# Cross attention scores contracted in 64-row halves of the array, with the maxima split before they are turned

**Profiler page.** The page is one execution under the profiler, slowest core; times in us unless marked ns, Lnnn a source line. Parts: engine busy times, 40 slices in busy tenths (PEclk is TensorE's granted clock), DMA queues, the critical chain, the costliest instruction groups (busy, mean ns, idle before and its releaser), DMA issues.

```text
span 570.4 us, 8806 instructions; the slowest of 8 cores (565.7 to 570.4 us)
## 1 busy us (share of the span) xinstructions
PE 514.2 (90%) x3209; PEld 350.9 (62%) x3209; DVE 336.5 (59%) x605; ACT 290.4 (51%) x470; POOL 147.2 (26%) x176
## 2 busy tenths in 40 slices
PE   4979888798898866999999999999999998999992
PEld 4857666577666645555556555555556443898881
DVE  3743364443476672897777878878787500533346
ACT  4302555435344120458776677767777697422222
POOL 1411958866565427111001001010000000000003
PEclk9989999799998996999999999999999999999997
DMA  8771564574762616946448182662611140222201
GB/s 233 180 222 35 155 181 124 153 144 110 120 205 85 106 56 127 94 116 120 90 85 133 57 128 60 119 116 67 121 57 56 39 123 0 78 72 56 55 2 60
DMA packets 35080, 59.02 MB, mean 103 GB/s; under 512 B 9929, under 2 KB 20874, under 8 KB 35034
## 3 DMA queue, kind: packets, MB, share of 16 engines
q1 hardware_dynamic: 29418, 48.18, 39.2%
q10 hardware_dynamic: 5616, 10.23, 6.6%
HBM read 49.10 MB, written 9.19 MB: 102 GB/s over the span
## 4 chain that ended last, share of the span: by engine, by line
PE 51%; DVE 4%; DMA 3%; issue 1%; ACT 1%; POOL 0%; ACTq 0%; DVEq 0%; POOLq 0%
PE c_ps_st L1731 12%; PE c_ps_pv L1745 11%; PE c_ps_mx L120 10%; DMA low_scratch<-c_size_col 3%; PE f_ps_u L1201 2%; PE f_ps_y L1221 2%; PE f_ps_u L1202 2%; PE f_ps_y L1224 2%; PE f_ps_g L1202 2%; PE f_ps_g L1201 2%; PE c_ps_mx L125 2%; PE c_ps_mx L72 1%; PE c_ps_mx L74 1%; DVE c_pmax L1861 1%; PE c_ps_mx L73 1%
## 5 line engine op out<-in xcount | busy, mean ns | idle before, releaser
L1830 ACT ACTIVATE c_prob<-c_ps_st 120x800 f32<-120x800 f32 (+1 forms) x192 | 156.6, 838 | 80.5 <-PE c_ps_st L1731 77.0
L1861 DVE TENSOR_REDUCE c_pmax<-c_ps_mx 128x1 f32<-128x480 f32 (+1 forms) x252 | 150.7, 651 | 33.2 <-PE c_ps_mx L120 32.7
L1745 PE MATMUL c_ps_pv<-c_prob,vaug 120*17 120x400 f32 (+1 forms) x768 | 83.2, 505 | 2.3 <-issue 2.3
L981 POOL TENSOR_TENSOR e_cx_l<-e_cx_f,e_cx_h 128x480 fp32r<-128x480 f32 (+1 forms) x48 | 61.2, 1284 | 26.8 <-ACT e_cx_h L752 25.8
L1731 PE MATMUL c_ps_st<-c_qst,kst 128*120 128x400 f32 (+1 forms) x144 | 40.8, 374 | 0.2
L1731 PE MATMUL c_ps_st<-qst,kst 128*120 128x400 f32 (+1 forms) x144 | 40.5, 362 | 0.0
L1731 PEld LDWEIGHTS c_ps_st<-c_qst,kst 128*120 128x120 f32 (+1 forms) x144 | 22.4, 182 | 26.5 <-issue 12.6
L1989 POOL CAST gate_h<-c_stage 128x512 fp32r<-128x512 int32 x12 | 7.3, 612 | 117.8 <-DMA c_stage<-gate 117.8
L120 PE MATMUL c_ps_mx<-kst,c_qst 96*128 96x480 f32 (+3 forms) x108 | 37.5, 399 | 0.1
L1731 PEld LDWEIGHTS c_ps_st<-qst,kst 128*120 128x120 f32 (+1 forms) x144 | 24.2, 182 | 18.0 <-issue 15.3
L752 ACT CAST e_cx_h<-e_cx_f 128x480 fp32r<-128x480 f32 (+1 forms) x36 | 21.4, 599 | 26.0 <-PE e_ps_v L634 26.0
(11 more groups left out here) (223 smaller groups left out, 1073.0 us busy)
## 6 DMA issues: line engine op xcount, KB each, us to landing
e_cx_f<-ctxT SPq DMA_DIRECT2D x32, 240.0 KB, 4.2
kst<-kparts_scratch SPq DMA_DIRECT2D x36, 180.5 KB, 6.4
e_cx_f<-ctxT SPq DMA_DIRECT2D x16, 242.0 KB, 3.9
f_stage<-down SPq DMA_DIRECT2D x14, 256.0 KB, 2.9
c_stage<-gate ACTq DMA_DIRECT2D x13, 256.0 KB, 3.2
c_stage<-up ACTq DMA_DIRECT2D x13, 256.0 KB, 2.9
c_stage<-down ACTq DMA_DIRECT2D x13, 256.0 KB, 2.9
e_stage<-wqkv SPq DMA_DIRECT2D x6, 512.0 KB, 5.9
```

Source lines behind the costliest of these rows:

```text
L981: nc.gpsimd.tensor_tensor(cx_l[:, n % CX, 0:w], cx_f[:, n % CF, 0:w], cx_h[:, n % CX, 0:w].bitcast(F32), ALU.subtract).then_inc(cx_split, 1)
L1745: done = nc.tensor.matmul(ps_pv[32 * c:32 * c + VW, 0:REP * SEQ], vaug[0:KTN[k], b, k, GROUPS * part + c, :], prob[0:KTN[k], s % 2, c, :], ...
L1830: nc.scalar.activation(prob[0:KTN[k], s % 2, 2 * pair:2 * pair + 2, :], ps_st[0:KTN[k], pair, :, 0:REP * SEQ], ACT.Exp).then_inc(exp_done[ ...
L1861: nc.vector.reduce_max(out, scores, AX.X).then_inc(mx_read, 1)
```

**Starting point.**

| what | value |
|---|---|
| device time, median of 3 runs | 573.8 us (572.98 to 574.66) |
| the profiled execution's own time | 572.19 us |
| its span, slowest core (core 0) | 570.4 us |
| spans of the eight cores | 565.7 to 570.4 us |
| PE busy | 514.2 us (90%) |
| DVE busy | 336.5 us (59%) |
| ACT busy | 290.4 us (51%) |
| POOL busy | 147.2 us (26%) |

**Reference program.**

```python
# x: (32, 100, 512), context: (32, 1444, 512); 32 query heads, 8 key and value heads, head size 16
q = (rmsnorm(x, ln_w) @ wq.T).reshape(B, 100, 32, 16)
k = (context @ wk.T).reshape(B, 1444, 8, 16)
v = (context @ wv.T).reshape(B, 1444, 8, 16)
k, v = repeat(k, 4, axis=heads), repeat(v, 4, axis=heads)
scores = einsum('bhqd,bhkd->bhqk', q, k) / sqrt(16)
out = einsum('bhqk,bhkd->bhqd', softmax(scores), v)
x = layernorm(x + out @ wo.T)
```

**Change tried.** Each group now has a half of the array for itself: group 0 lies in rows 0 to 47 and group 1 in rows 64 to 111, both over the same 400 columns. The matmuls that make scores for maxima contract 48 rows of one half, and successive ones alternate between the halves; the transposed scores contract 50 rows, 48 and the two parts of the maxima. The number of matmuls of a step is as before. The last 16 columns of each group still go through a stack with zeros, which ScalarE now fills by two copies a batch element instead of a DMA. The negated maxima are split into their two parts ahead of the transpose, by two operations on 128 x 12 elements; after the transpose one copy is left where a copy and a subtraction stood. They are sent by 8 DMAs a part (6 before). The maxima of the part ahead run 6 steps ahead instead of 5 and are placed in twos. Three of the four rounded copies after each of two transposes of the output stage go from VectorE to ScalarE. GpSimd sets a whole third key stack to one, ahead of its load, and no longer clears the query stacks.

```diff
-COLS = 2 * REP * SEQ
-FULL, REST = divmod(COLS, P)
-PER_PAIR = FULL * UNITS + 1
-MAXIMA = PAIRS * PER_PAIR
+ROW = 64
+COLS = REP * SEQ
+GROUP_FULL, GROUP_REST = divmod(COLS, P)
+FULL, REST = 2 * GROUP_FULL, 2 * GROUP_REST
+PER_PAIR = FULL * UNITS
+MAXIMA = PAIRS * (PER_PAIR + 1)
 UR = CTX // UNITS + 1
 R0 = [0, UR, CTX - UR]
 REST_COLS = (2 * UNITS - 1) * REST
-MROW_DMAS = 2 * (PAIRS + 1)
+MROW_DMAS = 2 * 2 * 2
 KST_DMAS = 2 * TERMS
-QST_DMAS = 2 * TERMS + TERMS
+QST_DMAS = 2 * TERMS
...
-def load_query_stacks(queue, queries, rest_queries, qparts, b, loaded):
+def load_query_stacks(queue, queries, qparts, b, loaded):
 
     for group in range(2):
         for r, kind in enumerate((0, 1, 0)):
-            at = STACK * group + HD * r
+            at = ROW * group + HD * r
             src = qparts[kind, b].rearrange("a (g d i) t -> g d a (i t)", g=2, i=REP)[group]
-            cols = slice(group * REP * SEQ, (group + 1) * REP * SEQ)
-            queue.dma_start(queries[at:at + HD, :, cols].bitcast(F32), src).then_inc(loaded, 16)
-            if group == 1:
-                rest = rest_queries[at:at + HD, :, (UNITS - 1) * REST:UNITS * REST].bitcast(F32)
-                queue.dma_start(rest, src[:, :, REP * SEQ - REST:REP * SEQ]).then_inc(loaded, 16)
-
-
-def load_maxima_rows(queue, queries, part, high, low, loaded):
-
-    for r, (rows, rest) in enumerate((high, low)):
-        to = queries[2 * STACK + r:2 * STACK + r + 1, part * PAIRS:(part + 1) * PAIRS, :].bitcast(F32)
+            queue.dma_start(queries[at:at + HD, :, :].bitcast(F32), src).then_inc(loaded, 16)
+
+
+def copy_rest_queries(nc, queries, rest_queries, copied):
+
+    for group in range(2):
+        rows = slice(ROW * group, ROW * group + STACK)
+        first = (UNITS - 1) * REST + group * GROUP_REST
+        nc.scalar.copy(rest_queries[rows, :, first:first + GROUP_REST], queries[rows, :, GROUP_FULL * P:COLS].bitcast(F32)
+                              ).then_inc(copied, 1)
+
+
+def load_maxima_rows(queue, queries, part, rows, rest, loaded):
+
+    for group in range(2):
+        at = ROW * group + STACK
+        to = queries[at:at + 2, part * PAIRS:(part + 1) * PAIRS, :].bitcast(F32)
         for a in range(PAIRS):
-            queue.dma_start(to[:, a, 0:FULL * P], rows[a * FULL:(a + 1) * FULL, :].bitcast(F32)).then_inc(loaded, 16)
-        queue.dma_start(to[:, :, FULL * P:COLS], rest[:, :].bitcast(F32)).then_inc(loaded, 16)
+            first = (group * PAIRS + a) * 2 * GROUP_FULL
+            queue.dma_start(to[:, a, 0:GROUP_FULL * P], rows[first:first + 2 * GROUP_FULL, :].bitcast(F32)).then_inc(loaded, 16)
+            queue.dma_start(to[:, a, GROUP_FULL * P:COLS], rest[a:a + 1, :, group * GROUP_REST:(group + 1) * GROUP_REST].bitcast(F32)
+                            ).then_inc(loaded, 16)
+
+
+def column(pair, tile):
+
+    group, tile = divmod(tile, GROUP_FULL)
+    return (group * PAIRS + pair) * GROUP_FULL + tile
 
 
 def maximum(n):
 
-    h, rest = divmod(n, MAXIMA)
-    pair, rest = divmod(rest, PER_PAIR)
-    tile, unit = divmod(rest, UNITS)
-    return h, pair, tile, unit
+    h, i = divmod(n, MAXIMA)
+    if i >= PAIRS * PER_PAIR:
+        return h, i - PAIRS * PER_PAIR, FULL, 0
+    pair, i = divmod(i, PER_PAIR)
+    i, group = divmod(i, 2)
+    tile, unit = divmod(i, UNITS)
+    return h, pair, group * GROUP_FULL + tile, unit
 
 
 def scores_to_reduce(nc, out, queries, rest_queries, keys, tile, unit):
 
     if tile < FULL:
-        return nc.tensor.matmul(out[:, 0:UN[unit]], queries[:, tile * P:(tile + 1) * P], keys[:, U0[unit]:U0[unit] + UN[unit]],
+        group, tile = divmod(tile, GROUP_FULL)
+        rows = slice(ROW * group, ROW * group + STACK)
+        return nc.tensor.matmul(out[:, 0:UN[unit]], queries[rows, tile * P:(tile + 1) * P], keys[rows, U0[unit]:U0[unit] + UN[unit]],
                                 start=True, stop=True)
...
+                elif step == "max" and at[0] == MAXIMA // 2:
+                    act.wait_ge(qst0_ready, 1)
+                    act.wait_ge(qst0_in, 16 * QST_DMAS)
+                    copy_rest_queries(nc, qst0, qrest0, qrest0_copied)
...
-        LEAD = 5
+        LEAD = 6
...
-            parts = [now[0:1], now[1:2], now[2:3], now[3:]]
+            parts = [now[0:2], [], now[2:], []]
...
                         sp.wait_ge(st_full[i], KT * (h - SLOTS + 1))
+                elif h > 1:
+                    sp.wait_ge(k_ones[h], 1)
                 load_key_stacks(nc.sync, kst[h % SLOTS], kparts[b], part, kst_in[h % SLOTS])
...
-
-                rows = slice(0, P if b < QB else 2 * STACK)
+                if n % MAXIMA == PAIRS * PER_PAIR and b > 0:
+                    pe.wait_ge(qrest_copied, 2 * b)
+
                 at = part * PAIRS + pair
-                scores_to_reduce(nc, ps_mx[:, bank, :], qst[b % QB][rows, at, :], qrest[b % QB][rows, at, :], kst[h % SLOTS][rows, pair, :],
+                scores_to_reduce(nc, ps_mx[:, bank, :], qst[b % QB][:, at, :], qrest[b % QB][:, at, :], kst[h % SLOTS][:, pair, :],
                                  tile, unit).then_inc(mx_full, 1)
...
             def turn_maxima(h):
-                pe.wait_ge(nmax_done, h)
+                pe.wait_ge(nsplit_done, h)
                 bank = to_bank(("turn", h))
-                nc.tensor.transpose(ps_mx[0:PAIRS * FULL, bank, 0:P], nmax[:, :], ident[:, :])
+                nc.tensor.transpose(ps_mx[0:2 * PAIRS * FULL, bank, 0:P], nsplit[:, :, :, :].rearrange("p g r t -> p (g r t)").bitcast(F32),
+                                    ident[:, :])
                 nc.tensor.transpose(ps_mx[0:PAIRS, bank, P:P + UNITS * REST], prest[:, h % 2, :],
...
                 for group in range(2):
-                    done = nc.tensor.matmul(ps_st[0:KTN[k], pair, group, 0:REP * SEQ], kst[h % SLOTS][:, pair, K0[k]:K0[k] + KTN[k]],
-                                            qst[h // HALVES % QB][:, h % HALVES * PAIRS + pair, group * REP * SEQ:(group + 1) * REP * SEQ],
-                                            start=True, stop=True)
+                    rows = slice(ROW * group, ROW * group + STACK + 2)
+                    done = nc.tensor.matmul(ps_st[0:KTN[k], pair, group, 0:COLS], kst[h % SLOTS][rows, pair, K0[k]:K0[k] + KTN[k]],
+                                            qst[h // HALVES % QB][rows, h % HALVES * PAIRS + pair, :], start=True, stop=True)
                 done.then_inc(st_full[pair], 1)
 
...
+            def rest_queries(b):
+                if b < QB:
+                    act.wait_ge(q_zeroed[b], 1)
+                act.wait_ge(qst_in[b % QB], 16 * QST_DMAS * loads(b, QB))
+                copy_rest_queries(nc, qst[b % QB], qrest[b % QB], qrest_copied)
+
+            def turned_high(step, full, high_done, high):
+                kind, b = step
+                act.wait_ge(full, b + 1)
+                nc.scalar.copy(high, ps_mx[:, bank_of(step), 0:CH * SEQ].rearrange("p (c q) -> p c q", c=CH)).then_inc(high_done, 1)
+
+            def tokens_high(b):
+                if b > 0:
+                    act.wait_ge(proj_full, b)
+                turned_high(("o_turned", b), oT_full, oT_high, oT_h[:, :, :])
+
+            def normed_high(b):
+                if b == 0:
+                    act.wait_ge(q_sent, 2 * 16 * CH)
+                turned_high(("x2_turned", b), x2T_full, x2T_high, x2T_h[:, :, b * SEQ:(b + 1) * SEQ])
+
+            highs = {"o_turned": tokens_high, "x2_turned": normed_high}
+
...
+                if k == 0 and h % HALVES == 1 and h // HALVES + 1 < BATCH:
+                    rest_queries(h // HALVES + 1)
+                for kind, at in step_work(s)[2]:
+                    if kind in ("o_turned", "x2_turned"):
+                        highs[kind](at)
...
-                    nc.vector.tensor_reduce(nmax[:, :].rearrange("p (a t) -> p a t", a=PAIRS), pmax[:, h % 2], AX.X, ALU.max,
-                                            negate=True).then_inc(nmax_done, 1)
+                    nc.vector.tensor_reduce(nmax[:, :], pmax[:, h % 2], AX.X, ALU.max, negate=True).then_inc(nmax_done, 1)
+                    dve.wait_ge(nmax_done, h)
+                    nc.vector.tensor_copy(nsplit[:, :, 0, :], nmax[:, :].rearrange("p (g t) -> p g t", t=GROUP_FULL)).then_inc(nhigh_done, 1)
+                    dve.wait_ge(nhigh_done, h)
+                    nc.vector.tensor_tensor(nsplit[:, :, 1, :], nmax[:, :].rearrange("p (g t) -> p g t", t=GROUP_FULL),
+                                            nsplit[:, :, 0, :].bitcast(F32), ALU.subtract).then_inc(nsplit_done, 1)
...
-                turned = ps_mx[0:PAIRS * FULL, bank, 0:P]
+                turned = ps_mx[0:2 * PAIRS * FULL, bank, 0:P]
                 rest = ps_mx[0:PAIRS, bank, P:P + UNITS * REST].rearrange("p (u c) -> p c u", u=UNITS)
                 dve.wait_ge(m_full, h)
                 if h > 1:
                     dve.wait_ge(mrow_in, 16 * MROW_DMAS * (h - 1))
-                nc.vector.tensor_copy(mrow_h[:, :], turned).then_inc(mhi_done, 1)
```

(83 more changed lines are left out.)

13 lines of the change are left out of this document (7 added, 6 removed).

**After the run.** Run time went up by 2.2%.

The changed kernel takes 587.0 us (median of 4 runs, 583.61 to 590.55) against 574.09 us before: a ratio of 1.0223, 95% interval 1.0188 to 1.0257. It is slower, and outside the range of 530 to 564 us. In each comparison, executions over 1.5% slower than the fastest of the same kernel, in which some cores ran at a lower clock, are left out of the ratio.

A forecast was written before the change was run, and what follows sets the result against it. TensorE was taken to set the pace in cross attention. Overlapping halves would cut 84.5 steps from 2.72 to about 2.39 us, 28 us less, with other stages unchanged: 546 us, range 530 to 564 us.

The forecast's parts named there:

- the encoding stage would stay as it is within 2 us: Encoding stage, and likewise the feed forward part: expected to keep their time within 2 us.
- matmuls in different halves overlap and each couple saves about 0.16 us: Attention steps on TensorE: the second matmul hides behind the first, about 0.16 us a couple, some 0.55 us a step.
- 0.33 us a step over 84.5 steps, 28 us: Cross attention: steps of 2.72 us become about 2.39 us, 28 us less over 84.5 steps.
- VectorE and ScalarE would keep part of the saving: Attention steps: VectorE needs 2.17 us a step, ScalarE 1.92 us and a little more, so not all saving arrives.
- Part 0 of the attention was taken for one like the others: Cross attention: all 84.5 steps counted at the same 0.33 us saving, with no separate term for part 0.
- the strongest way to the other side: Attention halves don't overlap; splits, ScalarE copies, late transfer cost 0.3 us a part, some in encoding: about 577 us; slower 0.06.

**Why the prediction was wrong.**

**The main cause.** The forecast was 546 us after 574 us; the changed kernel took 587.0 us. The scores for maxima are also made in the encoding stage, 36 of them with 48 rows in one half of the array, each alone among matmuls of the whole array. There they overlap with nothing. Each put 0.28 us more between its neighbours, and from about 160 to 179 us on TensorE stood at half clock for 10 to 51 us at a stretch, where before it was 3.4 us: on the slowest core from 182 to 205 us it was busy for 23.00 of 23 us at a clock of 0.50 and did 86 matmuls where the kernel before did 109. The first exponential came at 262.8 instead of 231.9 us, 31 us later (22 us on the median of the eight cores). With those matmuls alone put back on the whole array, the changed kernel took 561.4 us instead of 587.0, and the first exponential came at 230.1 us on the median core, as before. With those matmuls alone cut to 64 rows, half of the array, the kernel before took 591.2 us instead of 574.6; cut to 66 rows, 575.8 us.

The 31 us have two parts, which can be estimated only roughly. The gaps are 36 x 0.28 = 10 us of TensorE. From 157 to 205 us the granted clocks, 0.59 and 0.50 against 0.93 and 1.00, give 43.5 us at half clock against 3.5 us, and 40 us more at half clock cost at most 20 us. That the two make 30 us is in part luck: from 205 us to the first exponential this core had another 31 us at half clock, against 10 us before, and waits hide part of all of it. That the clock has a large share shows between the cores, which all have the same gaps: from 157 to 213 us the core with the latest first exponential (262.8 us) had a mean clock of 0.54 and the one with the earliest (245.4 us) 0.87. That is 37 us more at half clock, worth at most 18 us, and 17.4 us lie between the two.

The Trainium skill, TensorEngine Tiling (Array Packing), section on tiling modes, says that a change of the tiling mode, unlike a change of the tile, drains TensorE. The trace agrees: the gap is there with 64 rows and not with 66 (median of the matmul 486 and 388 ns), which is where the half of the array ends. What holds the clock at half is a separate question, and it is open (see part 0 below).

**That the encoding stage would stay as it is within 2 us: wrong, and the step that failed.** It lasted 31 us longer on the slowest core. The prediction took the saving of a half-array matmul from the attention steps and never asked what it costs in the other place where the same function is called. The sum had no term for the 36 matmuls among whole-array work, and none for the clock: the rows showed 1.00 in the attention steps, and that was taken as given.

**That matmuls in different halves overlap and each couple saves about 0.16 us: right.** Two transposed scores take 0.35 to 0.44 us where they took 0.53, and two scores for maxima 0.38 us where they took 0.60.

**0.33 us a step over 84.5 steps, 28 us: right in kind, too large.** Parts 1 to 7 of the attention, of 12 steps each, went from 215.9 to 194.6 us on the median of the eight cores, 21.3 us over 84 steps: 0.25 us a step. On core 0 the parts saved 4.0, 3.1, 3.8, 3.0, 4.1, 1.6 and 2.0 us, so three of seven came near the forecast (12 x 0.33 = 4.0 us) and the others fell short; the last of them lay behind the 84.5 steps that the forecast counted, which ended at 460 us. That VectorE and ScalarE would keep part of the saving was right: from 310 to 460 us TensorE's weight loads for the scores waited 13.6 us for VectorE's maxima and 19.0 us for ScalarE's exponentials, against 3.9 and 3.0 us before. TensorE stayed the busiest engine, 49.06 us of the 50 from 300 to 350 us. In the changed kernel with its encoding stage repaired, the order of before (5 steps ahead, one by one) left those parts at 194.1 us, so the saving isn't the order's.

**Part 0 of the attention was taken for one like the others: wrong.** It took 42.9 us instead of 35.7, and TensorE stood at half clock for 20 to 24 us of it. That is independent of the encoding stage: with that one repaired, part 0 still took 42.6 us. With whole-array matmuls for the maxima made in part 0 as well, it took 36.4 us on the median core. What brings and holds the half clock is open. In the encoding stage 64-row matmuls did it and 66-row ones didn't. In part 0 whole-array matmuls among halves took it away on seven cores of eight in one execution, while in two others four and five cores had a mean clock as low as without them (0.931 to 0.955). And with 64-row maxima among whole-array scores everywhere, four cores stood at half clock through 68 us of part 0 and three not at all, while parts 1 to 7, with the same mix, ran at full clock on all eight.

**That the strongest way to the other side was halves that don't overlap, 577 us: wrong in its cause.** They do overlap. The rival also named some loss in the encoding stage, but from the added splits and copies. With these kept and only the half-array matmuls of that stage put back on the whole array, the first exponential came at 230.1 us on the median core, against 231.2 us before: they cost nothing there that shows.

**What to carry to other kernels.**

Before a matmul is moved to a half of the array, list every place that issues it and what stands before and behind it there: here a half paid where its neighbour on TensorE worked in the other half, and cost 0.3 us where the neighbours used the whole array. Put the granted clock of each stage into the sum as a term of its own: a busy TensorE is no sign of full clock, and in the changed kernel the core with the most time at half clock was the slowest. A helper that two stages share is best given its shape by the caller; here whole-array maxima in the encoding stage alone turned 2.2% slower into 2.2% faster.

**What the runs showed of the hardware.**

- TensorE stayed at half clock for tens of microseconds while it was never idle: 23.00 of 23 us after the change, 40.00 of 40 us where 64-row maxima stood among whole-array scores. In that second case another core, in the same 40 us of the same execution, was as busy, at full clock: 208 matmuls where the first did 115. The Trainium skill, TensorE: Matmul & The Clock Gate, Part 1, tells of two levels, half for an idle engine and full for a busy one. The two levels agree with the rows, 0.50 and 1.00; that a busy engine leaves the lower one does not, in these stretches, and here the measurement decides.
- The boundary of a half is sharp. With the encoding stage's maxima over 64 rows the median matmul took 486 ns, the clock from 182 to 205 us was 0.57 and the kernel took 1.0299 of the time before; over 66 rows it was 388 ns, 0.97 and 1.0022.
- The clock fell at about 175 us in the kernel before as well, after TensorE had idled for 2 us, and was back after 3.4 us. With half-array matmuls in that stage it came back after 24 us on four cores of eight.
- Which cores stood at half clock, and how long, differed within one execution and between executions: with whole-array maxima in the encoding stage and in part 0 it was one core of eight in the profiled execution, and four executions ran from 554.0 to 572.3 us.
